# Rearranged tail of a step on all engines: x fetched one step ahead, first layer's moments and rows amid the step, last graph's copies ahead of widening

## What was changed

On SyncE, x of group t + 3 is fetched in step t behind the stores of q and k, into the half that group t + 1 has left; before, x of group t + 2 was fetched at the start of step t. From step 1 on (`ahead`), VectorE makes the first layer's moments and normalised rows of group t + 2 amid the step instead of at its end, and GpSimd the reciprocal root between them ahead of the edges instead of after the third. VectorE makes `n_lo` behind `add_edge(p, 0)`, and `x2`, its moments and `xn2` come ahead of `y` and `c_lo`. ScalarE copies the last graph's transposed probabilities ahead of `rden_wide` and `n_hi`, and makes `c_hi` behind the first exponentials of the next group. TensorE does `flip(3)`, `scores(p, 0)`, `weigh(2)`, `weigh(3)` and `wo` earlier among the pair taps, and the gates take all products with `c_hi` before those with `c_lo`. The loop covers 10 steps instead of 12, with two more written out at the end.

```diff
--- before.py
+++ after.py
@@ -276,10 +276,10 @@
 
             for t in range(-2, 2):
                 step(t, t % 2)
-            with eng.Fori(0, (NG - 4) // 2) as i:
+            with eng.Fori(0, (NG - 6) // 2) as i:
                 step(2 * i + 2, 0)
                 step(2 * i + 3, 1)
-            for t in range(NG - 2, NG + 2):
+            for t in range(NG - 4, NG + 2):
                 step(t, t % 2)
 
 
@@ -328,9 +328,6 @@
                 sp.dma_start(bias_n[row:row + 1, :], b_msg.unsqueeze(0)).then_inc(ld_vec, 16)
 
             def step(t, q):
-                if has(t) and has(t + 2):
-                    groups(sp, xn1_made, t)
-                    sp.dma_start(xt[:, q], x_g[t + 2]).then_inc(x_in[q], 16)
                 if has(t):
                     groups(sp, x2_made, t - 1)
                     sp.dma_start(xr[:, :, :], x_g[t]).then_inc(xr_in, 16)
@@ -344,11 +341,15 @@
                 if has(t + 1):
 
 
-                    groups(sp, qk_stacked, t, 10 * 16)
                     for n in range(2):
                         groups(sp, qk_lo_made[n], t + 1)
+                        if n == 0:
+                            groups(sp, qk_stacked, t, 10 * 16)
                         sp.dma_start(qk_dram[n].rearrange("w c n -> c w n"),
                                      qk_split[n][:, :, :].bitcast(F32)).then_inc(qk_out[n], 16)
+                if has(t + 1) and has(t + 3):
+                    groups(sp, xn1_made, t + 1)
+                    sp.dma_start(xt[:, 1 - q], x_g[t + 3]).then_inc(x_in[1 - q], 16)
                 if has(t - 1):
 
                     groups(sp, u_made, t - 1)
@@ -452,12 +453,15 @@
                     rstd(mv1, ve1, rstd1, moments1, var1_made, rstd1_made, 0)
                     return
                 if has(t + 1):
+                    ahead = not (isinstance(t, int) and t <= 0)
+                    if ahead and has(t + 2):
+                        rstd(mv1, ve1, rstd1, moments1, var1_made, rstd1_made, t + 2)
                     landed(gp, adj_in, t + 1, 1 - q)
                     groups(gp, mask_made, t + 1)
                     for b in range(G):
                         count(gp, probT_full, t * (2 * G) + (2 * b + 2) if has(t) else 0)
                         edge(t + 1, b, 1 - q)
-                        if b == (1 if isinstance(t, int) and t == -1 else 2) and has(t + 2):
+                        if not ahead and b == 2 + t and has(t + 2):
                             rstd(mv1, ve1, rstd1, moments1, var1_made, rstd1_made, t + 2)
                         if b == 2 and isinstance(t, int) and t == -1:
 
@@ -622,17 +626,17 @@
                 copy_probT(1)
                 exp(t, 3)
                 copy_probT(2)
-                if has(l):
-                    groups(act, nmp_full, l)
-                    groups(act, gin_full, l - 1)
-                    nc.scalar.activation(n_hi[:, :], ps_nmp, ACT.Copy).then_inc(n_hi_made, 1)
+                copy_probT(3)
                 if has(t):
                     groups(act, rden_made, t, G)
                     groups(act, spread_full, t - 1)
                     nc.scalar.activation(rden_wide[:, :, :],
                                          rden[:, :, :].rearrange("p b h -> p (b h)").unsqueeze(2)
                                          .broadcast_to([P, G * H, HD]), ACT.Copy).then_inc(rden_widened, 1)
-                copy_probT(3)
+                if has(l):
+                    groups(act, nmp_full, l)
+                    groups(act, gin_full, l - 1)
+                    nc.scalar.activation(n_hi[:, :], ps_nmp, ACT.Copy).then_inc(n_hi_made, 1)
                 if has(t):
                     groups(act, spread_full, t)
                     groups(act, wo_full, t - 1)
@@ -642,15 +646,15 @@
                     groups(act, rg_made, l - 1)
                     nc.scalar.activation(ghn[:, :], ps_ghn, ACT.Identity,
                                          bias=vec[:, V_HH + 2:V_HH + 3]).then_inc(ghn_made, 1)
-                    groups(act, y_made, l)
-                    groups(act, gin_full, l - 1)
-                    nc.scalar.activation(c_hi[:, :], y[:, :], ACT.Relu).then_inc(c_hi_made, 1)
                 if isinstance(t, int) and t == -1:
                     setup(2, 4)
                     values(0)
                     setup(4, SU)
                 exp(p, 0)
                 if has(l):
+                    groups(act, y_made, l)
+                    groups(act, gin_full, l - 1)
+                    nc.scalar.activation(c_hi[:, :], y[:, :], ACT.Relu).then_inc(c_hi_made, 1)
 
                     groups(act, oT_made, l - 1)
                     groups(act, r_full, l)
@@ -835,11 +840,15 @@
                     low_qk(1, p)
                     row_max(t, 1)
                     denominator(t, 0)
+                    if has(t + 2) and ahead:
+                        moments_1(t + 2, q)
                     add_edge(t, 2)
                     row_max(t, 2)
                     denominator(t, 1)
                     add_edge(t, 3)
                     row_max(t, 3)
+                    if has(t + 2) and ahead:
+                        normalise_1(t + 2, q)
                     denominator(t, 2)
                 if has(l):
                     groups(dve, near_made, l)
@@ -853,12 +862,7 @@
                     V_.tensor_tensor(out_t[:, q].rearrange("p b n -> p (b n)"), ps_outT,
                                      x2[:, q].rearrange("p b n -> p (b n)"), ALU.add).then_inc(out_made, 1)
                 even_columns()
-                if has(l):
-                    groups(dve, n_hi_made, l)
-                    groups(dve, gin_full, l - 1)
-                    V_.tensor_tensor(n_lo[:, :], ps_nmp, n_hi[:, :].bitcast(F32), ALU.subtract
-                                     ).then_inc(n_lo_made, 1)
-                if has(t + 2):
+                if has(t + 2) and not ahead:
                     moments_1(t + 2, q)
                 if isinstance(t, int) and t == -1:
                     setup(2, FIRST_PAIRS)
@@ -866,36 +870,41 @@
                                      ALU.add).then_inc(pairs_summed, 1)
                     setup(FIRST_PAIRS, SU)
                 add_edge(p, 0)
+                if has(l):
+                    groups(dve, n_hi_made, l)
+                    groups(dve, gin_full, l - 1)
+                    V_.tensor_tensor(n_lo[:, :], ps_nmp, n_hi[:, :].bitcast(F32), ALU.subtract
+                                     ).then_inc(n_lo_made, 1)
                 if has(t):
                     groups(dve, av_full, t, G)
                     groups(dve, spread_made, t)
                     V_.tensor_tensor(aT[:, :], ps_av, aT[:, :], ALU.mult).then_inc(aT_made, 1)
-                if has(l):
-
-                    groups(dve, conv2_full, l)
-                    groups(dve, odd_res_made, l)
-                    V_.scalar_tensor_tensor(y_halves[:, :, :, 1], ps_pairs, scale12[:, 1:2], odd_res[:, :, :],
-                                            ALU.mult, ALU.add).then_inc(y_made, 1)
                 row_max(p, 0)
                 if has(t):
                     groups(dve, wo_full, t)
                     dve.wait_ge(xr_in, t * 16 + 16)
                     V_.tensor_tensor(x2[:, q].rearrange("p b n -> p (b n)"), ps_wo,
                                      xr[:, :, :].rearrange("p b n -> p (b n)"), ALU.add).then_inc(x2_made, 1)
+                if has(t):
+                    groups(dve, x2_made, t)
+                    moments(x2[:, q], st2, mv2, stats2, moments2, t, 1)
+                if has(l):
+
+                    groups(dve, conv2_full, l)
+                    groups(dve, odd_res_made, l)
+                    V_.scalar_tensor_tensor(y_halves[:, :, :, 1], ps_pairs, scale12[:, 1:2], odd_res[:, :, :],
+                                            ALU.mult, ALU.add).then_inc(y_made, 1)
+                if has(t):
+                    groups(dve, rstd2_made, t)
+                    groups(dve, h2T_full, t - 1)
+                    normalise(xn2, x2[:, q], mv2, rstd2, xn2_made)
                 if has(l):
                     groups(dve, c_hi_made, l)
                     groups(dve, gin_full, l - 1)
                     V_.scalar_tensor_tensor(c_lo[:, :], y[:, :], 0.0, c_hi[:, :].bitcast(F32),
                                             ALU.max, ALU.subtract).then_inc(c_lo_made, 1)
-                if has(t):
-                    groups(dve, x2_made, t)
-                    moments(x2[:, q], st2, mv2, stats2, moments2, t, 1)
-                if has(t + 2):
+                if has(t + 2) and not ahead:
                     normalise_1(t + 2, q)
-                if has(t):
-                    groups(dve, rstd2_made, t)
-                    groups(dve, h2T_full, t - 1)
-                    normalise(xn2, x2[:, q], mv2, rstd2, xn2_made)
                 if has(l):
                     groups(dve, r_tanh_made, l)
                     V_.tensor_scalar(rz[:, 0], rz[:, 0], 0.5, 0.5, ALU.mult, ALU.add).then_inc(r_made, 1)
```

(30 more changed lines are left out.)

## The program it belongs to

```python
h = maximum(layernorm(x), 0)
scores = q @ k.T / sqrt(HD) + adj * W_e          # masked by adj
x = x + (softmax(scores) @ v) @ W_o.T
h = maximum(layernorm(x), 0)
y = relu(bn(conv17(relu(bn(conv1(h))))) + h)     # x_conv, along the nodes
s = h @ w_se.T + b_se
A = exp(-|s_i - s_j|^2) * adj
n = A @ relu(h @ w_msg.T + b_msg)                # x_nmp
r = sigmoid([y, n] @ w_ir.T + h @ w_hr.T + b)
z = sigmoid([y, n] @ w_iz.T + h @ w_hz.T + b)
c = tanh([y, n] @ w_in.T + b + r * (h @ w_hn.T + b))
x = x + (1 - z) * c + z * h
```

## The kernel as it stood

| | |
|---|---|
| time, median of 3 runs | 645.75 us (645.07 to 647.05) |
| profiled execution: time, span | 646.4 us, 644.6 us |
| busy: TensorE / its weight loads | 590.4 us (92%) / 511.7 us |
| busy: VectorE / ScalarE / GpSimd | 462.7 / 484.0 / 470.3 us |
| TensorE busy in 208 to 244 us, granted clock | 35.80 of 36 us, 1.00 |
| TensorE busy in 0 to 60 us, granted clock | 30.98 of 60 us, 0.80 |
| TensorE busy in 590 to 645 us, granted clock | 41.54 of 55 us, 0.93 |

### Profiler output for the unedited kernel

How to read it: one execution, slowest core, us unless ns; L and a number is a source line. 1 busy time by engine, 2 the same in 40 slices (tenths; PEclk the granted TensorE clock), 3 DMA queues, 4 the chain that set the end, 5 groups by cost and what they waited for, 6 DMA issues and landing times. The chain is left out here.

```text
span 644.6 us, 14920 instructions
## 1 busy us (share of the span) xinstructions
PE 590.4 (92%) x4938; PEld 511.7 (79%) x4938; DVE 462.7 (72%) x951; ACT 484.0 (75%) x1550; POOL 470.3 (73%) x347
## 2 busy tenths in 40 slices
PE   2574799999999999999999999999999999999884
PEld 2453688988888888989888888988888888879783
DVE  2581579697878878787878888787878788775522
ACT  2474496978789796969787896969797888969431
POOL 6947167887969697878869696978879696953233
PEclk9857599999999999999999999999999999999997
DMA  5928182543627191735437281826345372700000
GB/s 180 222 68 168 33 192 43 160 103 119 129 98 163 33 219 42 175 70 156 101 114 135 88 173 33 197 64 170 75 146 100 114 130 73 174 17 19 2 18 16
DMA packets 51392, 69.79 MB, mean 108 GB/s; under 512 B 4523, under 2 KB 38852, under 8 KB 47140
## 3 DMA queue, kind: packets, MB, share of 16 engines
q1 hardware_dynamic: 51364, 69.44, 44.5%
HBM read 48.25 MB, written 20.97 MB: 107 GB/s over the span
## 5 line engine op out<-in xcount | busy, mean ns | idle before, releaser
L540 ACT ACTIVATE prob<-prob,minus_max 128x128 f32<-128x128 f32 x512 | 198.1, 395 | 20.6 <-DVE minus_max L792 20.6
L419 POOL TENSOR_TENSOR prob<-prob,neg 128x1024 f32<-128x1024 f32 x64 | 157.7, 2465 | 5.0
L415 POOL TENSOR_TENSOR prob<-adj_t,we 128x1024 f32<-128x1024 f32 x64 | 124.0, 1938 | 23.5 <-PE ps_t L1067 18.8
L540 ACT ACTIVATION_READ_ACCUMULATOR prob<-prob,minus_max 128x1 f32 x512 | 99.5, 194 | 0.0
L1027 PE MATMUL ps<-h_hi,w_hi 128*128 128x256 f32 (+1 forms) x272 | 81.8, 301 | 2.3 <-POOL h_lo L429 2.3
L750 DVE TENSOR_TENSOR prob<-ps_s,prob 128x1024 f32<-128x1024 f32 x48 | 57.8, 1205 | 35.9 <-PE ps_s L987 35.9
L792 DVE TENSOR_REDUCE minus_max<-prob 128x8 f32<-128x1024 f32 x64 | 77.7, 1215 | 1.1
L1027 PE MATMUL ps<-h_hi,w_lo 128*128 128x256 f32 (+1 forms) x272 | 78.0, 287 | 0.0
L1027 PE MATMUL ps<-h_lo,w_hi 128*128 128x256 f32 (+1 forms) x272 | 78.0, 287 | 0.0
L551 ACT ACTIVATE probT<-ps_t 128x512 f32<-128x512 f32 x128 | 68.9, 593 | 11.1 <-PE ps_t L1067 11.1
L1067 PE MATMUL ps_t<-ident,prob 128*128 128x128 f32 x512 | 71.4, 284 | 0.0
(11 more groups left out here) (204 smaller groups left out, 1626.2 us busy)
## 6 DMA issues: line engine op xcount, KB each, us to landing
Q<-qk_dram SPq DMA_DIRECT2D x64, 256.0 KB, 4.8
qk_dram<-q_split SPq DMA_DIRECT2D x16, 512.0 KB, 2.8
qk_dram<-k_split SPq DMA_DIRECT2D x16, 512.0 KB, 3.5
K<-qk_dram SPq DMA_DIRECT2D x32, 256.0 KB, 7.2
K<-qk_dram SPq DMA_DIRECT2D x64, 128.0 KB, 7.8
xt<-in_x_dram SPq DMA_DIRECT2D x16, 256.0 KB, 4.6
adj_t<-in_adj_dram SPq DMA_DIRECT2D x16, 256.0 KB, 2.7
xr<-in_x_dram SPq DMA_DIRECT2D x16, 256.0 KB, 2.7
```

Of the source, the lines that this page charges most:

```text
L415: gp.tensor_tensor(prob[:, b], adj_t[:, parity, b].unsqueeze(1).broadcast_to([P, H, P]), we[:, :].unsqueeze(2).broadcast_to([P, H, P]), AL ...
L419: gp.tensor_tensor(prob[:, b], prob[:, b], neg[:, b].unsqueeze(1).broadcast_to([P, H, P]), ALU.add).then_inc(edge_made, 1)
L540: last = nc.scalar.activation(prob[:, b, h], prob[:, b, h], ACT.Exp, bias=minus_max[:, b, h:h + 1], accum_out=sums[:, b, h:h + 1])
```

## Measured

The kernel now needs 13.2% more time.

| | before | changed |
|---|---|---|
| time, median of four executions | 645.5 us (645.07 to 647.05) | 731.03 us (729.63 to 733.52) |
| ratio, 95% interval | | 1.132 (1.128 to 1.137): slower |
| profiled execution: time, span | 646.4 us, 644.6 us | 729.63 us, 727.8 us |
| mean granted clock of TensorE | 0.96 | 0.926 |

A forecast was written before the change was run, and what follows sets the result against it. The prediction took TensorE to bound the middle of the kernel. Its terms, -2.5 + 1.1 + 0.9 + 1.0 = +0.5 us on 645.75 us, gave about 646.3 us, with a range of 642.3 to 650.5 us.

The forecast's parts named there:

- The mid-step moments and normalise fit in VectorE's idle time.: VectorE amid the step: the moved moments and normalise fit in its idle time before the exponentials; no cost was counted.
- TensorE was said to be the bound.: Middle of the kernel: TensorE 99.4% busy at full clock; the change can only remove, add or move waits.
- The gain of an earlier `xn2`, forecast as 2.5 us.: Later steps: `xn2` some 2 us earlier removes short waits for `xn` and `h_lo` and end-of-step gaps: -2.5 us.
- The gates, forecast as +1 us for a few steps.: Later `r_full` pushes VectorE's three operations on `rz` against GpSimd's `rg`; conv1 waits in a few steps: +1 us.
- The start and the end.: Step 0: K wait ahead of spread and weigh(2), +1.1 us; end: `r_full` seventh product instead of third, +0.9 us.

## Afterwards

### Why the prediction was wrong

The main cause of the loss is that the change puts the four normalise instructions of the first layer amid the step, where GpSimd runs its edge operations without a pause. VectorE and GpSimd took turns there, instruction by instruction: each normalise of 128x128 stood behind one GpSimd operation of 1.9 to 2.4 us. Four of them took 7.98 us in the step that was read, instead of 1.09 us (over the whole kernel the 64 took 106.4 us instead of 17.4 us). `AT`, the transposed `A` of the second layer and next in VectorE's program, came late, and TensorE waited 54.5 us for it in 13 steps. With the normalise alone put back at the step's end the kernel took 655.66 us instead of 731.03 us. With the normalise amid the step, and only what that needs (its moments, GpSimd's root and an earlier fetch of x), added to the kernel before, it took 722.39 us.

Point by point:

- **"The mid-step moments and normalise fit in VectorE's idle time."** This step failed, and it made 75 of the 85 us. The prediction took the four normalise instructions at the 1.1 us that they cost where they stood, and gave their new place no price at all. The moments did stay short (0.82 us for the four first instructions of one step), the four normalise instructions took seven times as long. The trace of before had the sign: at that place `AT`, from two operands in SBUF, took 1.5 us on average, while the same operation took 0.71 us on average in the changed kernel, where it ran behind the others. The prediction priced a collision with GpSimd for one VectorE instruction of the gates, and not for the four that moved under GpSimd's longest stretch. This was not the only miss: with the normalise back at its old place the kernel still took 655.66 us, above the top of the range, 650.5 us.
- **It is the number of GpSimd instructions waited for, not the bytes, that costs.** The same rows in one instruction (with one graph's mean and root for all four) took 2.04 us in the step that was read, and the kernel 654.26 us; in eight instructions they took 10.7 us, and the kernel 766.15 us. The eight stood behind five GpSimd instructions and not eight: three of them took 0.30 us. With GpSimd's edge operations cut to two of eight heads the normalise instructions took 0.53 us on average instead of 1.72 us, and the kernel 651.61 us. The Trainium skill bears on this in "SBUF — State Buffer", section "Who interferes with whom": a VectorE instruction in a mode that uses both its ports, which `tensor_scalar` can enter, or one that reads two operands from SBUF beside a GpSimd instruction that reads SBUF, shares a port pair with GpSimd as an exclusive lock, and the second to issue blocks until the first has finished. The traces agree: 7.98 us for four, with four GpSimd instructions ending in that time.
- **TensorE was said to be the bound.** That held before (99.4% busy) and is why the wait cost in full: TensorE works through a fixed program and had next to no idle time in which to catch up. The wait was also paid again in clock: after 4.3 us idle the granted clock was 0.66 over the next 5 us and the taps ran every 0.21 us instead of 0.12 us. The normalise amid the step raised TensorE's busy time by 23.4 us (605.7 us, against 582.3 us with the normalise put back); the other parts of the change lowered it by 8.1 us, so against the kernel before it grew by 15.3 us (590.4 to 605.7 us). The prediction expected added or moved waits only, and no change of busy time. The parts 54.5 (wait for `AT`), 15.3 (busy time), 9.0 (waits for `h_lo`, the low part of the second layer's h: 3.3 to 12.3 us), 2.7 (K) and 1.0 (the last `oT`) sum to 82.5 us of the 83.2 us by which the span grew.
- **The gain of an earlier `xn2`, forecast as 2.5 us.** In the steps that were read, `xn2`, the second layer's normalised rows, began 2.7 us ahead of the first tanh instead of 0.6 us behind it, and the one short wait for it in the steps (0.5 us) is gone. The other half, shorter waits for `h_lo`, turned the other way: they grew by 9 us.
- **The gates, forecast as +1 us for a few steps.** The waits that were forecast came, in all 15 steps, but nine times as large: 9.0 us. VectorE's first operation on the z gate, which stands behind the tanh, ran beside GpSimd's product in every step: 1.54 us on average instead of 0.49 us. With the normalise put back (655.66 us) the waits for `h_lo` were 12.2 us instead of 3.3 us, about as much as the 10 us that remain. That the new order of the gates (all products with `c_hi` ahead of those with `c_lo`) is their cause, as forecast, is not shown. With the old order on top the kernel took 659.55 us, and the operation still 1.47 us. The waits for `h_lo` fell to 3.1 us, but waits of 11.3 us for `c_lo`, the low part of the gates' input, took their place. The change also makes `c_lo` behind `xn2`, so a reading that fits is that the new order of the gates covers a delay that this part brings. A kernel with `c_lo` earlier was not run, and the cause of the last 10 us stays open.
- **The start and the end.** From the landing of K in step 0 to the transposes of `xn2` the changed kernel took 10.7 us (63.64 to 74.31 us) instead of 9.8 us, so 0.9 us more; 1.1 us were forecast. At the end, seven products instead of three stand ahead of the last step's first tanh; 0.9 us were forecast, and the last wait of TensorE, for `oT`, grew from 5.9 to 6.9 us. The wait for K was itself 1.9 us longer; why was not tested.

### What to carry to other kernels

An instruction's duration belongs to the place where it was read: before you move VectorE work from SBUF to SBUF, look at what GpSimd runs at the new place, and count up to one GpSimd instruction for each VectorE instruction that moves (here four stood behind four, and eight half as large behind five). If such work has to stand beside a busy GpSimd, make it few and large instructions, or keep it where GpSimd pauses. A group whose mean is several times that of the same operation elsewhere (1.5 us against 0.6 us) is the sign that such turns are being taken.

### What was not expected of the hardware

- The cost of one instruction hardly went with its size: amid the step that was read, the one of 512 columns took 2.04 us, the four of 128 columns 1.8 to 2.5 us each, and of the eight of 64 columns five took 1.8 to 2.3 us and three 0.30 us, two of these between GpSimd's operations. Undisturbed, 128 columns took 0.34 us.
- Row maxima, which read one operand from SBUF, kept their time beside the same GpSimd edge operations: 1.21 us on average in both kernels. The moments, beside other GpSimd operations of two operands, kept theirs too (0.27 us each in both).
- A wait of 4.3 us on TensorE lowered its clock afterwards (0.66 over the next 5 us), and thirteen such waits raised TensorE's busy time by 23.4 us for the same instructions.
